# Four PSUM banks for attention scores, and row maxima through a ring of three single banks

**Trace summary.** How to read it: one execution, slowest core, us unless ns; L and a number is a source line. 1 busy time by engine, 2 the same in 40 slices (tenths; PEclk the granted TensorE clock), 3 DMA queues, 4 the chain that set the end, 5 groups by cost and what they waited for, 6 DMA issues and landing times.

```text
span 991.9 us, 14554 instructions; the slowest of 8 cores (976.1 to 991.9 us)
## 1 busy us (share of the span) xinstructions
PE 870.4 (88%) x5760; PEld 546.0 (55%) x5760; DVE 664.8 (67%) x1088; ACT 499.3 (50%) x926; POOL 207.8 (21%) x210
## 2 busy tenths in 40 slices
PE   1888999999879987899999988999788999865968
PEld 0544333333568864433333367887677888752437
DVE  4687999993582888699999348374724746845722
ACT  1314777778442621477778855242054236221743
POOL 2125124000020020512500000003486000326400
PEclk9997999999989999799999999999589999985988
DMA  6233320000510012332000054104435100253000
GB/s 167 78 87 98 100 67 18 1 1 2 136 55 1 17 42 58 98 99 65 20 2 2 1 131 72 11 1 78 99 97 144 43 1 1 64 126 95 17 1 13
DMA packets 20323, 54.81 MB, mean 55 GB/s; under 512 B 4530, under 2 KB 8916, under 8 KB 20255
## 3 DMA queue, kind: packets, MB, share of 16 engines
q1 hardware_dynamic: 15103, 38.44, 15.4%
q0 software_dynamic: 5152, 15.44, 5.6%
HBM read 32.96 MB, written 0.34 MB: 34 GB/s over the span
## 4 chain that ended last, share of the span: by engine, by line
PE 70%; DVE 16%; DMA 5%; ACT 5%; issue 2%; SPq 1%; DVEq 0%; ACTq 0%
PE ps L1453 18%; PE ps L1739 13%; PE ps L1724 12%; PE ps L1694 8%; DVE maxima L1297 4%; ACT prob L1025 3%; PE ps L1826 3%; PE ps L1828 3%; PE ps L1827 3%; PE ps L1439 2%; PE ps L1613 2%; DVE H L1143 1%; DVE cross_neg L1188 1%; PE ps L1703 1%; PE ps L1416 1%
## 5 line engine op out<-in xcount | busy, mean ns | idle before, releaser
L1297 DVE TENSOR_REDUCE maxima<-ps 128x2 f32<-128x1024 f32 x288 | 340.4, 1221 | 57.0 <-PE ps L1694 53.4
L1025 ACT ACTIVATE prob<-ps 128x512 f32<-128x512 f32 x576 | 301.1, 610 | 105.1 <-PE ps L1724 102.7
L1739 PE MATMUL ps<-prob,V 128*32 128x512 f32 (+1 forms) x1280 | 160.3, 573 | 3.9 <-ACT prob L1025 2.7
L1724 PE MATMUL ps<-q_stack,k_stack 56*128 56x512 f32 x512 | 148.7, 472 | 3.2 <-ACT prob L1025 3.2
L1724 PEld LDWEIGHTS ps<-q_stack,k_stack 56*128 56x128 f32 x512 | 68.5, 187 | 120.1 <-ACT prob L1025 102.1
L1694 PE MATMUL ps<-k_stack,q_stack 54*128 54x512 f32 x512 | 110.4, 468 | 14.3 <-DVE maxima L1297 10.8
L1694 PEld LDWEIGHTS ps<-k_stack,q_stack 54*128 54x128 f32 x512 | 49.7, 190 | 62.1 <-DVE maxima L1297 41.1
L1044 ACT ACTIVATE hid<-ps 128x512 f32<-128x512 f32 (+1 forms) x63 | 35.8, 568 | 89.9 <-PE ps L1453 78.1
L1826 PE MATMUL ps<-w_hi,hid_hi 128*128 128x288 f32 x234 | 71.3, 305 | 0.0
L1827 PE MATMUL ps<-w_hi,hid_lo 128*128 128x288 f32 x234 | 69.0, 295 | 0.0
L1828 PE MATMUL ps<-w_lo,hid_hi 128*128 128x288 f32 x234 | 69.0, 295 | 0.0
(11 more groups left out here) (188 smaller groups left out, 1457.7 us busy)
## 6 DMA issues: line engine op xcount, KB each, us to landing
ada_tile<-ada_w SPq DMA_DIRECT2D x3, 1944.0 KB
raw<-w_fc POOLq DMA_DIRECT2D x12, 432.0 KB, 3.8
raw<-w_fc POOLq DMA_DIRECT2D x12, 384.0 KB, 3.6
raw<-w_qkv SPq DMA_DIRECT2D x8, 432.0 KB, 10.7
q_stack<-high SPq DMA_DIRECT2D x24, 144.0 KB
k_stack<-high SPq DMA_DIRECT2D x24, 144.0 KB
mods<-mods_scratch SPq DMA_DIRECT2D x3, 864.0 KB, 4.2
raw<-w_fc_x POOLq DMA_DIRECT2D x8, 220.5 KB, 3.7
```

Source lines behind the costliest of these rows:

```text
L1025: nc.scalar.activation(prob[:, turn % 2, k], ps[:, score_bank(l, u)], ACT.Exp, scale=ATTN_SCALE).then_inc(exp_done, 1)
L1297: nc.vector.reduce_max(dst, ps[:, bank:bank + 2], AX_X).then_inc(aux_free, 1)
L1724: ins = nc.tensor.matmul(ps[:, score_bank(l, u), j * width:(j + 1) * width], k_of(head, SROWS, slice(kc * P, (kc + 1) * P)), q_of(l, head, ...
L1739: ins = nc.tensor.matmul(ps[TILE_HEADS * j:TILE_HEADS * (j + 1), 7, 0:width], V[:, kc, head * VW:head * VW + TILE_HEADS], prob[:, turn % 2 ...
```

**Old kernel.**

- time, median of 2 runs: 999.3 us (995.13 to 1003.47)
- the profiled execution's own time: 993.75 us
- its span, slowest core (of 976.1 to 991.9): 991.9 us
- TensorE matmul busy: 870.4 us, 88% of the span
- VectorE busy: 664.8 us, 67%
- ScalarE busy: 499.3 us, 50%
- VectorE row maxima (L1297), 288 instructions: 340.4 us
- ScalarE exp (L1025), 576 instructions: 301.1 us
- chain of waits, by engine: PE 70%, DVE 16%, DMA 5%, ACT 5%, issue 2%

**Reference program.**

```python
q, k, v = split_heads(modulate(layernorm(x), shift, scale) @ W_qkv + b_qkv)
scores = einsum('bhlm', q, k) / sqrt(18)
attn = softmax(scores, axis=-1)          # over all 1024 tokens, layers 0, 1 and 3
x = x + gate * (einsum(attn, v) @ W_proj + b_proj)
x = x + gate2 * (gelu(modulate(layernorm(x)) @ W_fc1 + b_fc1) @ W_fc2 + b_fc2)
```

**Patch.** Score units take banks 0 to 3 in turn in every pass. The auxiliary items after the first ones go through banks 4, 5 and 6 as a ring: a max unit takes two slots of it, a split or output item one. The maximum over two banks, one instruction before, becomes one instruction for each bank, and each counts up `aux_free`; the second matmul of a max unit waits for its own slot. In the sums a slot is free when the slot three before it has been reduced. The parameter `times` is 1 in every call before and is dropped.

```diff
-def aux_bank(l, n):
+def aux_slots(l, n):
+    return 2 if AUX[l][n][0] == "max" and n >= len(PLANS[l][0]) else 1
+
+def aux_slot(l, n):
+    return sum(aux_slots(l, k) for k in range(len(PLANS[l][0]), n))
+
+def freed_at(l, n):
+    return sum(aux_slots(l, k) for k in range(n + 1))
+
+def freed_before(l):
+    return sum(aux_slots(k, n) for k in range(l) for n in range(len(AUX[k])))
+
+def aux_bank(l, n, j=0):
     if n < len(PLANS[l][0]):
-        return 4 if n % 2 else 6
-    return 5 if n % 2 == 0 or n > AUX[l].index(("split", len(PASSES[l]) - 1)) else 3
+        return (4 if n % 2 else 6) + j
+    return 4 + (aux_slot(l, n) + j) % 3
 
 def score_bank(l, u):
-    last = COUNTS["unit"][l] - TT * PASS_UNITS[l][-1]
-    return u % 3 if u < last else (u - last) % 5
+    return u % 4
 
 def bank_user(l, u):
-    same = [v for v in range(max(0, u - 5), u) if score_bank(l, v) == score_bank(l, u)]
-    return same[-1] if same else None
+    return u - 4 if u >= 4 else None
...
# VectorE
-                            nc.vector.reduce_max(dst, ps[:, bank:bank + 2], AX_X).then_inc(aux_free, 1)
+                            if n < len(PLANS[l][0]):
+                                nc.vector.reduce_max(dst, ps[:, bank:bank + 2], AX_X).then_inc(aux_free, 1)
+                            else:
+                                for j in range(2):
+                                    nc.vector.reduce_max(dst[:, j:j + 1], ps[:, aux_bank(l, n, j)], AX_X).then_inc(aux_free, 1)
...
# TensorE, auxiliary()
-                        if n >= 2:
-                            pe.wait_ge(aux_free, aux + n - (n != len(first) and aux_bank(l, n - 1) != bank))
+                        if n == len(first):
+                            pe.wait_ge(aux_free, freed + n)
+                        if 2 <= n < len(first):
+                            pe.wait_ge(aux_free, freed + n - 1)
+                        elif n > len(first) and aux_slot(l, n) >= 3:
+                            pe.wait_ge(aux_free, freed + len(first) + aux_slot(l, n) - 2)
...
-                            for h in (h0, h0 + 1) * times:
-                                ins = nc.tensor.matmul(ps[:, bank + h % 2], q_of(l, h, TERMS, slice(t * P, (t + 1) * P)),
+                            for h in (h0, h0 + 1):
+                                if h > h0 and n >= len(first) and aux_slot(l, n) >= 2:
+                                    pe.wait_ge(aux_free, freed + len(first) + aux_slot(l, n) - 1)
+                                ins = nc.tensor.matmul(ps[:, aux_bank(l, n, h % 2)], q_of(l, h, TERMS, slice(t * P, (t + 1) * P)),
```

More of the change, by code:

```diff
@@ L670, in _ @@
                 for p, (s, _, t0, t1) in enumerate(PASSES[l]):
-                    sp.wait_ge(aux_free, before("aux", l) + AUX[l].index(("split", p)) + 1)
+                    sp.wait_ge(aux_free, freed_before(l) + freed_at(l, AUX[l].index(("split", p))))
                     pairs = STAGE_HEADS[l] // 2
@@ L1277, in _ @@
                     pair_low(2)
-                aux = before("aux", l)
+                aux, freed = before("aux", l), freed_before(l)
                 if l != CROSS:
@@ L1296, in _ @@
                             dst = maxima[:, p % 2, half, 0:m].rearrange("p (j h t) -> p j h t", j=2, t=t1 - t0)[:, :, pair, t]
-                            nc.vector.reduce_max(dst, ps[:, bank:bank + 2], AX_X).then_inc(aux_free, 1)
+                            if n < len(PLANS[l][0]):
[3 more added lines that the diff above has]
+                                    nc.vector.reduce_max(dst[:, j:j + 1], ps[:, aux_bank(l, n, j)], AX_X).then_inc(aux_free, 1)
                             if i == m - 1:
-                                dve.wait_ge(aux_free, aux + n + 1)
+                                dve.wait_ge(aux_free, freed + freed_at(l, n))
                                 nc.vector.reduce_max(neg_max[:, p % 2, 0:m], maxima[:, p % 2, :, 0:m].rearrange("p n i -> p i n"),
@@ L1666, in _ @@
                 pe.wait_ge(wq_chain, 7 * (l + 1))
-                aux, units, outputs = before("aux", l), before("unit", l), before("output", l)
+                freed, units, outputs = freed_before(l), before("unit", l), before("output", l)
                 if l == CROSS:
@@ L1672, in _, with auxiliary @@
                     count = [0]
-                    def auxiliary(item, times=1):
+                    def auxiliary(item):
                         n = count[0]
@@ L1750, in _ @@
                         row_groups = [item for item in items if item[0] == "max"]
-                        times = 2 if n < GH // UNIT_PARTS[l] and len(items) > 1 else 1
                         scores(turn, (0, 1))
                         for item in row_groups:
-                            auxiliary(item, times)
+                            auxiliary(item)
                         if n == 4:
```

**Effect.** Slower: a run takes 7.8% more time than it did.

| | before | after |
|---|---|---|
| time, median of all runs | 1005.15 us (10 runs) | 1081.29 us (11 runs) |
| ratio, 95% interval | | 1.078 [1.070, 1.086] |
| the profiled execution's own time | 993.75 us | 1083.95 us |
| its span, slowest core | 991.9 us | 1082.1 us |
| cores | 976.1 to 991.9 us | 1043.4 to 1082.1 us |

The changed kernel is slower by 7.8%, 76 us between the medians; the profiled execution by 90. Comparisons leave out executions in which one die ran at a lower clock than the other; in the first batch of experiments all but one of the runs of the kernel before were of that kind, so that batch gives no ratio and is read by times and rows.

The account below looks back on a forecast made before the run. The prediction took a loop of waits, no full engine, to set the period in layers 0 and 1's turns with max units. Its sum was 999 + 45 - 2 = 1042 us, range 1015 to 1062.

Parts of the forecast that it names:

- The new wait in each turn: In layers 0 and 1, a turn's last max matmul waits for its first maximum; 106 x 0.42 = 45 us.
- The turn's growth: Turns with max units in layers 0 and 1 grow by 0.25 + 0.17 = 0.42 us, to about 3.0.
- the old loop of waits: Turns of layers 0 and 1 before the change: score 3 waits for exp 0's bank, setting the 2.60 us period.
- I take the first bank being ready a little sooner, and one more matmul behind the wait, to cancel: In a turn's new loop, earlier bank readiness and the extra matmul offset each other, adding nothing to the 0.42 us.
- 0.69 + 0.13 = 0.82: In the new loop: 0.69 us for a 512-element maximum, against 0.52 for the exp, then 0.13 to the load.
- cuts this loop: Fourth score bank in turns with max units: score 3 then needs only the exp of the turn before.
- The late turns of each layer: Eleven turns without maxima in each layer, together with layer 3, may give back 2 us.
- The way to the other side: Short maxima cost 0.59 us, TensorE's wait hides, VectorE's 2.36 sets the turn: about 974 us; faster by over 2%, chance 0.06.

**Why the prediction missed the size.**

The forecast was 1042 us, 1015 to 1062, with a chance of 0.82 for slower by over 2%; the kernel took 1081 us, outside the range, a ratio of 1.078 [1.070, 1.086]. The new wait in each turn, forecast at 45 us, cost 61, and a term that the forecast did not have, TensorE's clock, cost some 16 to 27 us more.

**The main cause was as forecast.** A turn of layers 0 and 1 (TensorE computes score blocks 0 and 1, four blocks for the maxima, score blocks 2 and 3, and the products with V) writes four blocks of maxima through a ring of three banks, so its fourth max matmul waits until VectorE has finished the first maximum of the same turn, and scores 2 and 3 and the products with V stand behind that wait in TensorE's order. The turn went from 2.60 to 3.18 us. With bank 3 given back to the ring (four single banks for the maxima, three for scores, still one maximum instruction a bank) the turn was 2.60 us again and the kernel took 1004 us. With one more 256-column maximum put ahead of the turn's first maximum the turn grew by 0.33 us; the same instruction ahead of the turn's last maximum left it at 3.20.

**The turn's growth was mis-sized: 0.58 us where 0.42 was forecast.** The forecast took the old loop of waits, which ran over the turn's first exp and score 3, and put the first maximum in place of the exp. The step that failed is "I take the first bank being ready a little sooner, and one more matmul behind the wait, to cancel". The first maximum begins 0.77 us after the turn's start, not sooner than before (0.78), since TensorE still reports a max unit once, behind its second matmul; only the freeing was made finer. And behind the wait stand the fourth max matmul and both scores, 0.67 us to the products instead of 0.42 for score 3 alone. The forecast's 0.69 + 0.13 = 0.82 for the maximum and the signal was 0.75. Together with the products' 0.99 that is 0.77 + 0.75 + 0.67 + 0.99 = 3.18 us, against the sum's 3.02; over 106 turns the forecast's 45 us are 61. The two cores without a stretch of low clock show it: from first to last exp their two layers grew by 60.5 and 60.7 us.

**The clock was left out, and that carried the time out of the range.** With 61 us for the turns the sum would have been 999 + 61 - 2 = 1058 us, inside the range. But on six of eight cores TensorE was granted 1.2 GHz at the start of one layer's turns or of both, for up to ten turns of 5.02 us, some 50 us, which cost up to 16.8 us a layer; the time is that of the slowest core. With the wait filled by throwaway matmuls in the first eleven turns of each layer no core had such a stretch in the profiled execution, and the kernel took 1055 us beside 1079 for the changed kernel on the same chip: ratios of 1.061 [1.059, 1.064] and 1.088 [1.081, 1.095]. The clock's share is 24 us between these medians, (1.088 - 1.061) x 994 = 27 by the ratios, and about 76 - 61 + 1 = 16 by subtraction from the medians before and after the change, the 1 being what the late turns gave back. It differs from execution to execution, as the number of cores with a stretch does. The last 6 us of the miss are no step of the forecast: it started from 999 us, the median of two runs, and the ten runs of the kernel before have 1005.

**The fourth score bank.** The forecast that it "cuts this loop", so that score 3 no longer waits for an exp of the same turn, was right, and worth nothing beside the new wait: with the ring of three kept and the fourth score bank taken away the turn was 3.19 us. What it would be worth without that wait was not measured. The late turns of each layer (the eleven without maxima), forecast to give back up to 2 us together with layer 3, gave 0.6 to 0.7 us a layer, some 1.3 in all: the three ahead of the last pass gained about 2 us a layer from the fourth bank, and the last pass, the layer's last eight turns, which had five score banks before and now has four, lost most of that.

**The way to the other side,** that TensorE's wait would hide and each short maximum cost half of a double one, failed on both counts: TensorE's load stood until the first maximum was done, and a single maximum takes 686 ns, 0.56 of a double one's 1221, so that two single ones take 0.15 us more. By the Trainium skill, page "VectorE: DVE Perf Modes", section "The TRN2 errata — SBUF-src ops pay a fixed extra latency per instruction", a float32 addition of two tensors takes N + 151 cycles at 0.96 GHz; as an estimate that is 691 ns for 512 columns and 1224 for 1024, and this trace's maxima, reductions of one operand out of PSUM, agree within 1%. The 0.15 us, though, were nearly free where TensorE had no wait for the same turn's maximum: with four banks in the ring they cost 0 to 3 us a layer.

**What stays open:** why the clock rises early on one core and not on another. With a longer first maximum TensorE's array waits still longer, 0.89 us a turn instead of 0.56, and yet no core showed a long stretch in the profiled execution; and without the fourth score bank, with the same wait as in the changed kernel, none did either, and that execution took 1060 us. The throwaway matmuls show that the stretches were absent when the wait was filled, not that every such wait brings them, nor whether it is the filled idle time or the changed timing at the start of the turns that ends them.

**What to carry to other kernels.**

Before a pair of buffers is broken up into a ring, count the slots of one round of the loop and the ring's banks: when a round needs more slots than there are banks, its last write waits for a read of the same round, and all that stands behind it in the writer's order waits too. Sum such a loop with everything that stands between the wait and the loop's end, not only with what replaced the old wait; and ask at which instruction the writer reports, as a finer release on one side does not start the reader sooner while the other side still reports once for two. Where the loop leaves TensorE standing in each round, add its clock as a term, and look at every core, as the slowest sets the time.

**What the runs showed of the hardware.**

TensorE's granted clock can settle at 1.2 GHz in a loop that shows it busy for 37.08 of 40 us: at half speed the same turn takes 5.02 us instead of 3.18. On core 5 it stayed so for ten turns, up to the first output item, while cores 2 and 6 of the same execution, which had started their turns at the same low clock, were at full clock within a turn or two. In the kernel before, the clock was 0.50 at 85 to 90 us on core 5 too, and 1.00 from 95 us on. The Trainium skill, page "TensorE: Matmul & The Clock Gate", section "A second HAM failure mode: psum-queue depth-cycling", tells of a bf16 kernel whose clock goes to and fro between half and full as its matmul groups cycle through PSUM banks with short idles between them. This trace agrees in part: the loop cycles through banks with a short wait in each turn, and its clock was at the lower level (0.50); but here it did not go to and fro, it stayed low for 50 us and then high for the rest of the layer.
